# The attention's projections and output product as four column tiles of 32 tokens, the output product in plain fp32

## The edit

`project` and `output` write their 128 tokens as four matmuls of 32 tokens, each into 32 partitions of the bank. `output` takes one product with the fp32 operands `heads` and `wo`. So `split_wo`, the cast and the subtraction in `divide`, and the tiles for high and low parts are gone; `divide` multiplies straight into `heads`. `wo` is loaded into a tile of its own and no longer through the space of two V tiles, so `v_of` waits for no split. `late_rest` only keeps the layout of the memory. Two waits stand elsewhere than before: in `divide` the wait for the chunk before (`wo_done`) stands ahead of the multiplication, and `keep` waits for the last division that read `kept`. `project_features` and `project_values` stay as they were.

```diff
             for kd in range(KD):
-                i = nc.tensor.matmul(bank[:, 0:NPROJ], yT[:, kd, t * P:(t + 1) * P], wvp[:, kd, :],
-                                     start=(kd == 0), stop=(kd == KD - 1))
+                for k in range(0, P, DH):
+                    i = nc.tensor.matmul(bank[k:k + DH, 0:NPROJ], yT[:, kd, t * P + k:t * P + k + DH], wvp[:, kd, :],
+                                         start=(kd == 0), stop=(kd == KD - 1))
             i.then_inc(s["proj_done"], 1)
...
         def output(n, half, bank):
-            pe.wait_ge(s["ctx_ready"], NG2 * (n + 1) + (half if n == NC - 1 else 0))
+            pe.wait_ge(s["divided"], NG2 * (n + 1) + (half if n == NC - 1 else 0))
+            if n == 0:
+                pe.wait_ge(s["w_in"], 64)
             for t in range(2):
-                for a, b in PRODUCTS:
-                    for g in range(NG2):
-                        tokens = slice((half * 2 + t) * P, (half * 2 + t + 1) * P)
-                        i = nc.tensor.matmul(bank[:, t * D:(t + 1) * D], ctx_parts[a][:, g, tokens], wo[b][:, g, :],
-                                             start=((a, b, g) == (0, 0, 0)), stop=(a == 1 and g == NG2 - 1))
+                for g in range(NG2):
+                    for k in range(0, P, DH):
+                        at = (half * 2 + t) * P + k
+                        i = nc.tensor.matmul(bank[k:k + DH, t * D:(t + 1) * D], heads[:, g, at:at + DH], wo[:, g, :],
+                                             start=(g == 0), stop=(g == NG2 - 1))
             i.then_inc(s["wo_done"], 1)
...
-        def split_wo():
-            dve.wait_ge(s["w_in"], 64)
-            v.tensor_copy(wo[0][:], raw_o).then_inc(s["wo_hid"], 1)
-            dve.wait_ge(s["wo_hid"], 1)
-            v.tensor_tensor(wo[1][:], raw_o, wo[0][:], ALU.subtract).then_inc(s["wo_split"], 1)
-
...
             dve.wait_ge(s["pv_done"], last_of[G] + 1)
+            if G:
+                dve.wait_ge(s["divided"], G if g else (n - QC + 1) * NG2)
             v.tensor_copy(kept[:], cx[G % 2][:]).then_inc(s["cx_kept"], 1)
...
-            v.tensor_tensor(dd[:, g, q], source[:, q], dd[:, g, q], ALU.mult).then_inc(s["divided"], 1)
-            dve.wait_ge(s["divided"], done + 1)
             if n:
                 dve.wait_ge(s["wo_done"], n * 2)
-            v.tensor_copy(ctx_parts[0][:, g, q], dd[:, g, q]).then_inc(s["ctx_hid"], 1)
-            dve.wait_ge(s["ctx_hid"], done + 1)
-            v.tensor_tensor(ctx_parts[1][:, g, q], dd[:, g, q], ctx_parts[0][:, g, q],
-                            ALU.subtract).then_inc(s["ctx_ready"], 1)
+            v.tensor_tensor(heads[:, g, q], source[:, q], dd[:, g, q], ALU.mult).then_inc(s["divided"], 1)
```

More of the change, by code:

```diff
@@ L1100 @@
 V_RING = SEQ // P + 2 * TT
-PRODUCTS = ((0, 0), (0, 1), (1, 0))
 NG2, NP2 = H // HG, HG // 2
@@ L1108 @@
 TURNS = TT * 16
+LATE_REST = 1920
 def first_step(c):
@@ L1190, in attention_programs @@
     dd = sb("dd", [P, NG2, CH])
-    ctx_parts = [sb(f"ctx_{n}", [P, NG2, CH], F32R) for n in ("hi", "lo")]
-    wo = [sb(f"wo_{n}", [P, KD, D], F32R) for n in ("hi", "lo")]
+    heads = sb("heads", [P, NG2, CH])
     kept = sb("kept", [P, CH])
+    sb("late_rest", [P, LATE_REST])
     early_keys = sb("early_keys", [P, QC // 2, H, CH], F16)
@@ L1199, in attention_programs @@
     wvp = sb("wvp", [P, KD, NPROJ])
+    wo = sb("wo", [P, KD, D])
     bpb = sb("bpb", [P, H * DEPTH])
@@ L1211, in attention_programs @@
     early_moe = {1: V[:, 4 * TT:5 * TT, :], 2: V[:, 5 * TT:6 * TT, :]}
-    raw_o = V[:, 4 * TT - KD:4 * TT, :]
     S = [ps(f"S{i}", [P, 2, CH]) for i in range(NP2)]
@@ L1221, in attention_programs @@
                    "th_ready f_chain mono_used mono_one kf_ready qf_ready kT_done qT_done pv_done summed "
-                   "den_done dd_ready cx_kept norm_chain divided ctx_hid ctx_ready wo_hid wo_split wo_done added")
+                   "den_done dd_ready cx_kept norm_chain divided wo_done added")
     moe_in = [sems.enter_context(nc.semaphore(f"a_moe_in{i}")) for i in range(3)]
@@ L1286, in sync @@
         sp.dma_start(wvp[:, :, D:NPROJ], Wp.rearrange("(k p) n -> p k n", p=P)).then_inc(s["w_in"], 16)
-        sp.dma_start(raw_o, Wo.rearrange("(k p) n -> p k n", p=P)).then_inc(s["w_in"], 16)
+        sp.dma_start(wo[:], Wo.rearrange("(k p) n -> p k n", p=P)).then_inc(s["w_in"], 16)
         sp.dma_start(bpb[:], whole(bp, P)).then_inc(s["w_in"], 16)
@@ L1512, in v_of @@
             old = n * TT + t - V_RING
-            if (n, t) == (QC - 1, TT - KD):
-                act.wait_ge(s["wo_split"], 1)
             if old >= 0:
@@ L1553, in read_denominators @@
             if G >= NG2:
-                act.wait_ge(s["ctx_ready"], G - NG2 + 1)
+                act.wait_ge(s["divided"], G - NG2 + 1)
             nc.scalar.copy(dd[:, G % NG2, :], dn[:]).then_inc(s["dd_ready"], 1)
@@ L1701, in divide @@
             q = slice(0, CH) if half is None else slice(half * CH // 2, (half + 1) * CH // 2)
-            done = G if half is None else G + half
             dve.wait_ge(s["norm_chain"], G * 2 + (2 if half is None else half + 1))
@@ L1743, in rest @@
             queries_of(1)
-            split_wo()
             for m in range(NS // 2):
```

## What the kernel has to compute

```
paths = sigmoid(ln(x) @ Wp + bp)           # 8 heads x 5 path bits for each token
agree = pq * pk + (1 - pq) * (1 - pk)
sim   = cumprod(agree, -1).sum(-1) / 5     # similarity of two tokens, by head
attn  = softmax(causal(sim))
V     = ln(x) @ Wv
ctx   = attn @ V                           # 8 heads x 32 features
x     = x + ctx @ Wo
```

## Where the time went without the edit

| | |
|---|---|
| time, median of 3 runs | 1211.49 us (1208.98 to 1211.6) |
| span of the profiled execution | 1210.4 us (the page gives no other time of it) |
| TensorE busy | 1177.2 us (97% of the span), 11133 matmul records |
| VectorE, ScalarE, GpSimd busy | 901.9 (75%), 686.1 (57%), 272.6 us (23%) |
| mean granted TensorE clock | 0.993 |
| the attention's loop | from 409.6 to 804.6 us of the span |

### Its profile

The page is one execution under the profiler, slowest core; times in us unless marked ns, Lnnn a source line. Parts: engine busy times, 40 slices in busy tenths (PEclk is TensorE's granted clock), DMA queues, the critical chain, the costliest instruction groups (busy, mean ns, idle before and its releaser), DMA issues. The chain is left out here.

```text
span 1210.4 us, 28464 instructions
## 1 busy us (share of the span) xinstructions
PE 1177.2 (97%) x11133; PEld 876.4 (72%) x11133; DVE 901.9 (75%) x1963; ACT 686.1 (57%) x998; POOL 272.6 (23%) x322
## 2 busy tenths in 40 slices
PE   7999999999999999999999999988999999999998
PEld 6888899899889644434353443447888998988987
DVE  6867478888858877878779877567866459788874
ACT  4554554455444567786867778755455445544543
POOL 4652711221120000000000000014634601322422
PEclk9999999999999999999999999988999999999999
DMA  9702234434212733220442121007103515655522
GB/s 285 210 1 100 102 96 153 152 125 157 91 38 88 114 69 48 47 61 2 88 72 44 29 41 32 2 6 193 36 18 104 184 53 151 142 139 141 128 56 53
DMA packets 144992, 110.58 MB, mean 91 GB/s; under 512 B 73132, under 2 KB 132856, under 8 KB 144888
## 3 DMA queue, kind: packets, MB, share of 16 engines
q1 hardware_dynamic: 135672, 92.27, 29.0%
q0 software_dynamic: 9216, 16.85, 6.1%
HBM read 57.59 MB, written 34.73 MB: 76 GB/s over the span
## 5 line engine op out<-in xcount | busy, mean ns | idle before, releaser
L301 ACT ACTIVATE f_h<-f_up,vecT 128x512 f32<-128x512 f32 x256 | 176.4, 689 | 377.3 <-PE f_up L290 373.7
L1548 ACT ACTIVATE a_probs<-a_S 128x1024 f32<-128x1024 f32 (+3 forms) x320 | 273.0, 900 | 70.1 <-PE a_S L1441 36.7
L311 DVE TENSOR_TENSOR f_h_lo<-f_h,f_h_hi 128x512 fp32r<-128x512 f32 x256 | 176.4, 691 | 131.3 <-ACT f_h_hi L301 130.6
L1731 DVE TENSOR_TENSOR a_probs<-a_probs 128x2048 f32<-128x2048 f32 (+2 forms) x78 | 147.5, 1891 | 41.5 <-ACT a_probs L1548 39.5
L301 ACT ACTIVATE f_h_hi<-f_up,vecT 128x512 fp32r<-128x512 f32 x256 | 174.5, 682 | 0.0
L322 PE MATMUL f_down<-f_w_hi,f_h_hi 128*128 128x256 f32 x512 | 145.3, 284 | 0.7 <-DVE f_h_lo L311 0.7
L1458 PE MATMUL a_cx<-a_probs,a_V 128*32 128x512 f32 (+3 forms) x1280 | 144.7, 528 | 0.4 <-DVE a_dd L1709 0.4
L324 PE MATMUL f_down<-f_w_hi,f_h_lo 128*128 128x256 f32 x512 | 144.8, 283 | 0.0
L323 PE MATMUL f_down<-f_w_lo,f_h_hi 128*128 128x256 f32 x512 | 144.7, 283 | 0.0
L322 PE MATMUL f_down<-f_ew_hi,f_h_hi 128*128 128x256 f32 x512 | 143.6, 281 | 0.2
L323 PE MATMUL f_down<-f_ew_lo,f_h_hi 128*128 128x256 f32 x512 | 142.9, 279 | 0.0
(11 more groups left out here) (201 smaller groups left out, 2173.3 us busy)
## 6 DMA issues: line engine op xcount, KB each, us to landing
f_aT_all<-in_L_ffn_inter_w SPq DMA_DIRECT2D x32, 512.0 KB, 4.1
f_aT_all<-in_L_ffn_output_w SPq DMA_DIRECT2D x32, 512.0 KB, 4.9
slots_in<-f_zeros SPq DMA_DIRECT2D x16, 516.0 KB, 13.2
f_aT_all<-slots_in SPq DMA_DIRECT2D x16, 516.0 KB, 4.8
out<-x_all SPq DMA_DIRECT2D x9, 512.0 KB, 3.2
x_all<-in_L_attn_x SPq DMA_DIRECT2D x8, 512.0 KB, 9.0
moe_rows<-f_zeros SPq DMA_DIRECT2D x8, 512.0 KB, 8.5
a_moe<-moe_rows SPq DMA_DIRECT2D x6, 512.0 KB, 4.2
```

What stands on the lines that cost most here:

```text
L301: i = self.nc.scalar.activation(to, self.up_ps[k % UP_BANKS][:], ACT.Gelu_apprx_tanh, bias=bias)
L311: nc.vector.tensor_tensor(lo, h, hi, ALU.subtract).then_inc(self.h_split, 1)
L1548: nc.scalar.activation(probs[:, q % P_RING, hp * 2:hp * 2 + 2, lo:CH], S[hp][:, :, lo:CH], ACT.Exp).then_inc(exp_done[hp], 1)
L1731: v.tensor_tensor(total, total, probs[:, (q + 1) % P_RING, :, lo:CH], ALU.add).then_inc(s["summed"], 1)
```

## On the chip

Faster: a run takes 1.1% less time than it did.

The changed kernel takes 1197.47 us (median of 4 runs, 1196.79 to 1198.53) against 1210.7 us (median of 4, 1208.98 to 1211.6) of the kernel before: ratio 0.9894, 95% interval 0.988 to 0.9908, or 13.2 us less. The forecast was 1197.6 us. The profiled execution took 1198.53, with a span of 1196.2 against 1210.4.

The account below looks back on a forecast made before the run. TensorE, busy 382.8 of the loop's 395.0 us, was taken as the bound, with some waits on VectorE. 5.42 + 1.71 + 6.6 + 0 - 0.1 + 0.3 = 13.9 us gave span 1196.5, time 1197.6 us; range 1194 to 1205.

Parts of the forecast that it names:

- The projections, 6.6: Attention loop, 24 projections as column tiles: 0.30 to 0.31 us less each, less where TensorE waits; 6.6 us gained.
- VectorE 5.42: Attention loop: without casts, subtractions and weight split, five TensorE waits on VectorE shrink, four by 1.12, one by 0.94 us.
- the clock 1.71: Half-clock stretch after the TensorE wait ending at 443.44: no longer comes once that wait shrinks, 1.71 us gained.
- The output, 0: Fourteen output products in the loop: 1.72 to 1.76 us each against 1.71 with handover before, so no gain.
- The handover, 0.09 at every full-width piece: Context product ahead of a full-width matmul: handing over costs 0.09 us more than to another column tile.
- The new wait, 0.1 at one place: Division's multiplication now waits for the previous chunk's output, making the context product at 478.93 late: 0.1 us lost.
- What is late next? Not ScalarE: Loop's shortened TensorE waits: ScalarE does not take over; four waits stay on VectorE, 0.4 to 0.9 and 1.2 us.
- The end, +0.3: Attention's end: TensorE starts 0.7 us earlier, output groups take 0.45 more; 0.3 us gained, bounds -0.7 to +2.3.
- The wait is handed on: Rival, loop: exponentials come late next, so VectorE's 5.42 and the clock's 1.71 us are not realised; 1204.7 us, chance 0.12.
- The fourth pass is paid in full: Rival, fourteen loop outputs: each costs 2.16 instead of 1.62 us, adding 7.6; 1205 us, chance 0.08.
- the handover is not of the tile width: Rival, handovers: the 0.09 us comes from changing bank or operand and stays, 3.4 us less gain; 1201 us, chance 0.08.
- The weight loads come in a line: Rival, projections and outputs: the four tiles' 110 ns loads queue, 36 us more; 1240 us, slower above 75 ns a record, chance 0.03.

Follow-up runs that it names:

- e1: Changed kernel with its projections back at full width; 1204.28 us, ratio 0.9952 to the kernel before.
- e2: Kernel before with only the projections cut into column tiles; 1204.41 us, ratio 0.9955 to the kernel before.
- e4: Changed kernel with cast and subtraction behind each division and for the weights put back on VectorE, results unread; 1205.43 us, ratio 0.9956 to the kernel before.
- e3: Changed kernel with its output product at full width, still plain fp32; 1200.58 us, ratio 0.9915 to the kernel before.
- e6: Changed kernel with each chunk's query transposes issued before its key transposes, keys awaited only at first use; 1197.46 us, ratio 0.9887 to the kernel before.
- e9: Changed kernel with VectorE's statistics of chunk 3 moved behind the first read of chunk 2, nothing else; 1195.73 us, ratio 0.9874 to the kernel before.
- e10: Changed kernel with both the edits of e6 and e9, same file as e8, timed again; 1195.91 us, ratio 0.9874 to the kernel before.
- e8: Changed kernel with both the edits of e6 and e9; 1196.45 us, ratio 0.9879 to the kernel before.

## Looking back

### Why the prediction was right

The forecast span was 1196.5 us, measured 1196.2. That the two are so close is in part luck, as the steps show:

- **The projections, 6.6: the price right, the gain too high.** 1.00 us each against 0.99 forecast, no longer handover, and 6.8 to 6.9 us less work for TensorE. Of that the forecast took 0.6 as lost in two waits; the loops of e1 and e2 lost 1.6 to waits and kept 5.2 to 5.4 (by the medians 6.8 and 6.1).
- **VectorE 5.42 and the clock 1.71: right.** With VectorE's work back (e4) the loop has 5.5 us more idle time and 1.9 more work of TensorE, with one stretch at half clock. The waits on VectorE in the loop fell to 2.99, where "about 3" was forecast, and no wait took their place on ScalarE, except for 0.16 us at one context product that waits for an exponential at 617 (0.56; before, it waited 0.40 at 628 for VectorE's multiplication).
- **The output, 0: right in cause and sum.** 1.73 us and no handover against 1.71 with it. The Trainium skill, FP8 and Floating Point Precision, TensorE Precision Notes, lets true FP32 pass four times through the array. The estimate by passes alone, 2.16 from this and the 1.62 of the earlier trace rows, is not borne out: 1.93 at full width (e3), 1.73 in column tiles.
- **The handover, 0.09 at every full-width piece: right.** It goes with the tile's width: e1 and e3 have it back with bank and operands unchanged, 0.10 (0.96 for 0.86) ahead of a projection and 0.11 (0.75 for 0.64) ahead of an output. The Trainium skill, TensorEngine Tiling (Array Packing), Key Properties, has that a change of tiling mode drains TensorE; the rows fit this, though they show the delay and not the drain.
- **The new wait, 0.1 at one place: mis-sized, 0.33 at two places.** The multiplication waits for the output, and the context product for the multiplication (VectorE's row, then TensorE's, and last the same handover where nothing waits):

```profile
472.64 0.69 DVE L1708 TENSOR_TENSOR a_heads<-a_cx,a_dd 128x512 f32<-128x512 f32 x1 [1.85 <-PE a_misc L1411]
...
472.29 1.05 PE L1441 MATMUL a_S<-a_QT,a_early_keys 128*32 128x512 f16 x16
473.48 1.06 PE L1462 MATMUL a_cx<-a_probs,a_V 128*32 128x512 f32 x8
...
535.89 1.04 PE L1441 MATMUL a_S<-a_QT,a_early_keys 128*32 128x512 f16 x16
536.75 1.03 PE L1462 MATMUL a_cx<-a_probs,a_V 128*32 128x512 f32 x8
```

The multiplication ends at 473.33, and the context product that wants its bank starts at 473.48, 1.19 us after the scores ahead of it, where 0.86 is usual: 0.33 late, of which 0.14 is idle time. The same holds at 665.56. That is just past the 0.3 that the prediction had named as a sign of being wrong, 0.7 us in all for the 0.1 of the sum.

- **What failed: "What is late next? Not ScalarE".** The step asked ScalarE and VectorE, and not the DMA queue. The queries' transposes, issued behind those of the keys, were late next twice, 0.77 and 0.52 us, since the shorter projections bring TensorE there earlier: e1, with full-width projections, has neither wait. The loop's gain was 12.0 where its terms made 13.6. TensorE's idle time fell by 3.4 us: 5.2 less behind VectorE, against 1.3 more for the transposes, 0.3 at the two late context products and 0.2 at 617. But e6 shows that the larger of the two transposes' waits lies in the shadow of the stall near 440, which would have been 1.50 instead of the 1.2 forecast. In the sum the shortfall was made up, by luck, by what I hadn't forecast: 0.6 more at the end, and the 1.3 outside the attention.
- **The end, +0.3: mis-sized, at +0.9.** The clock fell 0.42 us after the restart and came back 3.83 us after it, not the 5.0 taken from before, so more of the groups ran at full clock; the bounds (-0.7 to +2.3) held it. In the profiled executions of e1, e9 and e10 the clock didn't fall there at all, and the end took 8.10 us, 2.3 less than before and so at the upper bound: the size of this term goes with the clock's fall, which differs between executions of the same file (e8 and e10).
- **The rivals.** "The wait is handed on" falls: e4 shows 8.0 us from VectorE's side, 7.4 of them in the loop. "The fourth pass is paid in full" and "the handover is not of the tile width" fall by e3 and e1. "The weight loads come in a line" falls by the rows: 62 ns a record in the projection (1.00 us / 16) and 54 in the output (1.73 / 32), under the 75 at which it would have decided.

### What to carry to other kernels

Ask of a matmul what runs ahead of it and behind it: here a full-width product amid column tiles paid for its width at the handover and between its own records, and cutting it into tiles of the neighbours' width gained though it made four times the instructions. An engine that gets faster arrives earlier at everything it waits for: ask all producers, the DMA queue too, which of them is late next. Price by the rows of the same shape, not by passes. Where several waits stand in a row on one engine, find which producer sets the last of them: removing an earlier one (e6) moves the time to the later, while moving the producer's work (e9) takes it away.

### What the runs showed of the hardware that was not expected

The fall of the clock behind a short stall is not a fixed consequence of the stall's length. Waits of 1.82 and 1.88 us and of 2.1 (e2 and e4, near 423, and e4, 442.71) were followed by full clock, those of 2.04, 2.5 (e2, near 443) and 1.96 (e4, 646.02) by some 3.4 us at half clock. So the 1.71 us put down to the clock are not a price that every execution pays. The timed executions of the kernel before, beside these runs, fit that: 23 of 27 had a mean granted clock of 0.994 or less and took 1209.7 to 1212.0 us, four had 0.997 and took 1208.9 to 1210.3 (the mean doesn't say where in the span the clock was low).

The pace of fp32 column tiles goes with the columns that move, and whether the four neighbours share the moving operand made no difference: 54 ns a record at 256 columns in the outputs, which share it, as in the earlier trace rows, where they don't; 62 at 296. That the loads of four such tiles don't queue was a matter of one row before the change; it now stands in 38 places.
